# Finishing the output rows inside the expert stage instead of in a last stage

**Trace summary.** One profiled execution on the slowest core, in us unless ns is written; L12 is line 12 of the kernel. 1 busy time (PEld: TensorE's weight loads), 2 busy tenths in 40 slices (PEclk: granted clock), 3 DMA queues, 4 the chain that ended last, 5 costly groups with the idle time before them and its releaser, 6 DMA issues.

```text
span 5530.0 us, 81297 instructions
## 1 busy us (share of the span) xinstructions
PE 4300.2 (78%) x25352; PEld 2458.1 (44%) x25352; DVE 2989.3 (54%) x5283; ACT 2322.0 (42%) x5098; POOL 1843.1 (33%) x2098
## 2 busy tenths in 40 slices
PE   4878777877777887778777787777859999999950
PEld 2444434443444443444444344434435666666630
DVE  4466666666666666766556666666552222222224
ACT  3654444444545444444445454444412333333320
POOL 1344444444444444444434344444430000000026
PEclk9888888888988888988889888888979999999975
DMA  9100000000000000000000000000004222222249
GB/s 292 30 28 20 22 23 21 20 24 25 20 21 28 21 22 23 20 21 28 21 21 20 24 24 21 24 21 20 20 24 133 67 72 84 84 80 77 84 136 346
DMA packets 269887, 291.95 MB, mean 53 GB/s; under 512 B 22416, under 2 KB 259024, under 8 KB 269392
## 3 DMA queue, kind: packets, MB, share of 16 engines
q1 hardware_dynamic: 257104, 252.01, 14.6%
q0 software_dynamic: 12288, 33.83, 1.7%
HBM read 142.27 MB, written 143.52 MB: 52 GB/s over the span
## 4 chain that ended last, share of the span: by engine, by line
PE 42%; DVE 25%; issue 11%; ACT 8%; POOL 5%; DMA 2%; ACTq 0%; POOLq 0%; DVEq 0%; SPq 0%
PE work L847 13%; PE work L1081 10%; PE score L1070 8%; ACT probs_all L1166 4%; PE work L922 3%; PE score L895 3%; PE work L1070 2%; DVE tmp L1663 2%; POOL probs_all L750 2%; DVE ropetmps L1413 2%; DVE rot L1419 1%; PE work L876 1%; DVE stats L1393 1%; DVE rot L1417 1%; POOL probs_all L757 1%
## 5 line engine op out<-in xcount | busy, mean ns | idle before, releaser
L1166 ACT ACTIVATE probs_all<-score 128x384 f32<-128x384 f32 (+2 forms) x2560 | 1120.8, 504 | 1682.0 <-PE score L895 1680.3
L750 POOL TENSOR_SCALAR_AFFINE_SELECT probs_all<-probs_all 128x512 f32<-128x512 f32 x1024 | 700.8, 685 | 2177.2 <-ACT probs_all L1166 2176.1
L922 PE MATMUL work<-probs_all,v_sb 128*32 128x192 f32 (+4 forms) x8192 | 683.8, 403 | 90.4 <-POOL probs_all L757 56.4
L895 PE MATMUL score<-qT,kT 64*128 64x384 f16 (+2 forms) x2560 | 576.0, 362 | 228.5 <-ACT probs_all L1166 221.5
L1004 PE MATMUL work<-zT,bT 128*128 128x512 f32 x512 | 300.3, 729 | 287.4 <-DVE xT L1512 287.4
L895 PEld LDWEIGHTS score<-qT,kT 64*128 64x128 f16 x2560 | 155.6, 94 | 744.0 <-ACT probs_all L1166 397.6
L807 POOL DMA_INDIRECT x_in<-gated,idx x32 | 33.8, 1057 | 1215.9 <-DMA gated<-attn 1203.5
L757 POOL TENSOR_SCALAR_AFFINE_SELECT probs_all<-probs_all 128x512 f32<-128x512 f32 (+1 forms) x512 | 370.3, 723 | 66.2
L922 PEld LDWEIGHTS work<-probs_all,v_sb 128*32 128x32 f32 x8192 | 168.3, 111 | 321.8 <-issue 203.6
L1707 DVE TENSOR_SCALAR probs_all<-score 128x512 f32<-128x512 f32 x80 | 55.4, 692 | 469.0 <-PE score L1070 469.0
L1460 DVE RECIPROCAL rden<-work 128x16 f32<-128x16 f32 x256 | 64.0, 250 | 450.8 <-PE work L930 450.8
(11 more groups left out here) (244 smaller groups left out, 8061.2 us busy)
## 6 DMA issues: line engine op xcount, KB each, us to landing
slots<-zeros SPq DMA_DIRECT2D x72, 520.0 KB, 9.2
gated<-x SPq DMA_DIRECT2D x36, 512.0 KB, 3.0
x_in<-in_x SPq DMA_DIRECT2D x32, 512.0 KB, 4.1
x<-in_x SPq DMA_DIRECT2D x32, 512.0 KB, 3.8
kept_x<-x SPq DMA_DIRECT2D x32, 512.0 KB, 2.9
kept_s<-s_out SPq DMA_DIRECT2D x32, 512.0 KB, 3.1
xn<-slots SPq DMA_DIRECT2D x20, 520.0 KB, 3.8
qk<-slots SPq DMA_DIRECT2D x20, 520.0 KB, 3.9
```

The source lines that it names most:

```text
L750: tri = pool.affine_select(out=pr[:, :, 0:P], in_=pr[:, :, 0:P], compare_op=ALU.is_ge, fill=0.0, base=0, pattern=[[0, GH], [1, P]], channe ...
L895: mm(score[c % 3][:, 0:heads * w].rearrange("p (h w) -> p h w", h=heads), kT[kind][rows_, kb, g // 2, :], qT[kind][rows_, at:at + heads, k ...
L922: last = mm(bank(name)[32 * j:32 * j + 32, kb * P:kb * P + w], v_sb[2 if kind else b][:, kb, 2 * (g // 2) + j % 2, :], pr[:, j, :], start= ...
L1166: f(pr[:, h0:h0 + 2 * heads - 1:2, :], score[chunk % 3][:, 0:heads * w].rearrange("p (h w) -> p h w", h=heads), ACT.Exp, scale=HD ** -0.5) ...
```

**Starting point.**

| | before |
|---|---|
| median of 3 runs (lowest, highest) | 5539.37 us (5538.62, 5540.93) |
| profiled execution: time | 5531.82 us |
| profiled execution: span | 5530.0 us |
| PE busy over the span | 4300.2 us (78%) |
| VectorE (DVE) busy | 2989.3 us (54%) |
| GpSimd (POOL) busy | 1843.1 us (33%) |
| DMA rate from 4700 to 5200 us (expert stage) | 82 GB/s, DMA engines 26% busy |
| DMA rate from 5400 to 5530 us (last stage) | 346 GB/s, DMA engines fully busy |

**Task.**

```python
def _L1_ffn_ref(x, Wr, W1, W2):          # 8 experts, D = 256, 1024 hidden
    ...
    kept = pos < cap
    flat = idx * cap + jnp.minimum(pos, cap - 1)
    disp = jnp.zeros((E * cap, D), t.dtype).at[flat].add(t * kept[:, None])
    ein = disp.reshape(E, cap, D)
    h = jax.nn.relu(jnp.einsum('ecd,edf->ecf', ein, W1))
    eout = jnp.einsum('ecf,efd->ecd', h, W2).reshape(E * cap, D)
    comb = jnp.where(kept[:, None], eout[flat], t)
    factor = jnp.where(kept, pmax, jnp.ones_like(pmax))
    return (comb * factor[:, None]).reshape(B, S, D)

xn = _layernorm(x, axis=-1)
s = _L1_attn_ref(xn, ...)
g = _silu(_L1_ffn_ref(xn, L1_ffn_Wr, L1_ffn_W1, L1_ffn_W2))
x = x + s * g
return x
```

**Modification.** Every row in `slots` now also carries its token's number (in column D + 1; zero where a slot is empty). In each expert step VectorE turns these numbers into two index lists: where to gather `kept_x` and `kept_s` from (an empty slot takes row 0), and where in the output to write (an empty slot gets a number beyond the output, which the bounds check drops). GpSimd gathers the 512 rows of both, VectorE forms `x + s * g` for slot rows and plain rows, and GpSimd scatters them to the output. Plain rows get `kept_x` and `kept_s` by direct loads. `gated` and the last stage are gone. The ticks that order the first stage are written as one table, with the same values; SyncE's queue in that stage is written as part of the pipeline.

```diff
-        gated = nc.dram_tensor("gated", [NSLOT + NTOK, D], F32, kind="Internal").ap()
...
-        end_x1 = [xn[0], xn[1], x2[1], tmp[2]]
-        end_g = [x_in, x2[0], x1, attn]
+        slot_x1, slot_s = [xn[0], xn[1]], [s_out, gate[0]]
...
@@ SyncE, expert stage
                     if j < PLAIN_STEPS:
                         if came(d, 2):
-                            sp.wait_ge(plain_stored.sems[j % 2], plain_stored.at(d - 2, j % 2))
-                        sp.dma_start(plain[j % 2][:, :, :], plain_rows(slots, d)).then_inc(plain_loaded.sems[j % 2], 16)
-                    if came(n, 2):
-                        store_rows(n - 2, nb)
-                    if j:
-                        store_plain(d - 1, 1 - j % 2)
...
+                            sp.wait_ge(plain_scattered.sems[j % 2], plain_scattered.at(d - 2, j % 2))
+                        alone(sp)
+                        for dst, src in ((plain[j % 2][:, :, :], plain_rows(slots, d)), (plain_x1[j % 2][:, :, :], rows(kept_x, d)),
+                                         (plain_s[j % 2][:, :, :], rows(kept_s, d)),
+                                         (idx[j % 2][:, :], kept_idx[bass.ds(d * P, P), :])):
+                            sp.dma_start(dst, src).then_inc(plain_loaded.sems[j % 2], 16)
...
@@ GpSimd, after the first stage
-            def gather(s, b):
-                pool.wait_ge(end_loaded.sems[b], end_loaded.at(s, b))
-                if came(s, DEEP):
-                    pool.wait_ge(out_stored.sems[b], out_stored.at(s - DEEP, b))
+            def scatter(rows_, to, done):
                 alone(pool)
                 for t in range(T):
                     pool.indirect_dma_start(
-                        end_g[b][:, t, :], None, gated[:, :],
-                        bass.IndirectOffsetOnAxis(ap=idx[b][:, t:t + 1], axis=0)).then_inc(end_gathered.sems[b], 16)
-            sequences(pool, gather)
+                        out[:, :], bass.IndirectOffsetOnAxis(ap=to[:, t:t + 1], axis=0), rows_[:, t, :], None,
+                        bounds_check=NTOK - 1, oob_is_err=False).then_inc(done, 16)
+
+            def scatter_slot(n, nb, j):
+                pool.wait_ge(slot_final.sem, slot_final.at(n))
+                scatter(rows_out[nb], slot_to[j], slot_scattered.sems[nb])
+
+            def scatter_plain(d, db):
+                pool.wait_ge(plain_final.sem, plain_final.at(d))
+                scatter(plain[db], plain_to[db], plain_scattered.sems[db])
+
+            def expert(e, b):
+                for j in range(STEPS):
+                    n, nb, d = e * STEPS + j, (b * STEPS + j) % 2, e * PLAIN_STEPS + j
+                    pool.wait_ge(slot_index.sem, slot_index.at(n))
+                    if came(n, 2):
+                        pool.wait_ge(slot_final.sem, slot_final.at(n - 2))
+                    alone(pool)
+                    for dst, src in ((slot_x1[nb], kept_x), (slot_s[nb], kept_s)):
+                        for t in range(T):
+                            pool.indirect_dma_start(
+                                dst[:, t, :], None, src[:, :],
+                                bass.IndirectOffsetOnAxis(ap=slot_from[j][:, t:t + 1], axis=0)).then_inc(slot_gathered.sems[nb], 16)
+                    if came(n):
+                        scatter_slot(n - 1, 1 - nb, (j - 1) % STEPS)
+                    if j < PLAIN_STEPS:
+                        scatter_plain(d, j % 2)
+            experts(pool, expert)
+            scatter_slot(E * STEPS - 1, (E * STEPS - 1) % 2, STEPS - 1)
...
@@ ScalarE, before it writes rows_out
-                                act.wait_ge(rows_stored.sems[nb], rows_stored.at(n - 2, nb))
+                                act.wait_ge(slot_scattered.sems[nb], slot_scattered.at(n - 2, nb))
...
@@ VectorE
-                tt(xn2[:, :, D], sc[:, PM], sc[:, NK], ALU.add).then_inc(route_ready.sem, 1)
+                chained(vb, tt(xn2[:, :, D], sc[:, PM], sc[:, NK], ALU.add), wait=False)
+                ts(xn2[:, :, D + 1], tokid[:, :], -float(S), None, ALU.add).then_inc(route_ready.sem, 1)
...
+            def find_tokens(n, nb, j):
+
+                token = rows_in[nb][:, :, D + 1]
+                v.wait_ge(rows_loaded.sems[nb], rows_loaded.at(n, nb))
+                if came(n):
+                    v.wait_ge(slot_index.sem, slot_index.at(n - 1))
+                if came(n, STEPS):
+                    v.wait_ge(slot_scattered.sems[1 - nb], slot_scattered.at(n - STEPS, 1 - nb))
+                ts(sc[:, EID], token, 0.5, None, ALU.is_lt).then_inc(vi, 1)
+                ts(slot_from[j][:, :], token, -float(NSLOT), 0.0, ALU.add, ALU.max).then_inc(vi, 1)
+                v.wait_ge(vi, vi_at(n, 2))
+                tt(sc[:, EID], sc[:, EID], sc[:, NOWHERE], ALU.mult).then_inc(vi, 1)
+                v.wait_ge(vi, vi_at(n, 3))
+                stt(slot_to[j][:, :], token, -float(NSLOT), sc[:, EID], ALU.add, ALU.add).then_inc(slot_index.sem, 1)
...
             def gate_rows(n, nb, d, db):
...
+                if slot:
+                    v.wait_ge(slot_gathered.sems[nb], slot_gathered.at(n - 1, nb))
+                    v.wait_ge(slot_gated.sem, slot_gated.at(n - 1))
+                    tt(rows_out[nb][:, :, :], rows_out[nb][:, :, :], slot_s[nb][:, :, :], ALU.mult).then_inc(slot_scaled.sem, 1)
+                if plain_:
+                    v.wait_ge(plain_gated.sem, plain_gated.at(d))
+                    tt(plain[db][:, :, :], plain[db][:, :, :], plain_s[db][:, :, :], ALU.mult).then_inc(plain_scaled.sem, 1)
+                if slot:
+                    v.wait_ge(slot_scaled.sem, slot_scaled.at(n - 1))
+                    tt(rows_out[nb][:, :, :], rows_out[nb][:, :, :], slot_x1[nb][:, :, :], ALU.add).then_inc(slot_final.sem, 1)
+                if plain_:
+                    v.wait_ge(plain_index.sem, plain_index.at(d))
+                    v.wait_ge(plain_scaled.sem, plain_scaled.at(d))
+                    tt(plain[db][:, :, :], plain[db][:, :, :], plain_x1[db][:, :, :], ALU.add).then_inc(plain_final.sem, 1)
...
                     if j < STEPS - 1:
                         take_rowsT(n + 1, 1 - nb)
+                        find_tokens(n + 1, 1 - nb, j + 1)
+                    if j < PLAIN_STEPS:
+                        find_plain(d, j % 2)
                     gate_rows(n, 1 - nb, d if j < PLAIN_STEPS else None, j % 2)
...
-            def last_part(s, b):
-                v.wait_ge(end_loaded.sems[b], end_loaded.at(s, b))
-                v.wait_ge(end_gathered.sems[b], end_gathered.at(s, b))
-                tt(end_g[b][:, :, :], end_g[b][:, :, :], end_s[b][:, :, :], ALU.mult).then_inc(end_multiplied.sem, 1)
-                v.wait_ge(end_multiplied.sem, end_multiplied.at(s))
-                tt(end_g[b][:, :, :], end_g[b][:, :, :], end_x1[b][:, :, :], ALU.add).then_inc(out_ready.sem, 1)
-            sequences(v, last_part)
```

**Effect.** Run time went down by 3.2%.

The kernel with the change took 5363.22 us (median of 4 runs, 5358.16 to 5367.02); the kernel before 5538.99 us (5535.97 to 5540.93). The ratio is 0.9683, 95% interval 0.9666 to 0.9699: 176 us, or 3.2%, faster.

A forecast was written before the change was run, and what follows sets the result against it. The prediction took TensorE to set the pace in the expert stage, at 28.8 us a step. From 5539.4 it took 181 us for the removed last stage and added 4 us of small costs: 5362 us, range 5346 to 5398.

The forecast's parts named there:

- The last stage is the gain: After TensorE's last matmul group: removing the 199 us stage where TensorE does nothing ends the span near 5349, 181 us less.
- The moved work is hidden under TensorE: Expert stage: added VectorE (some 6 us), GpSimd and DMA (about 145 GB/s) work fits under a 28.8 us step.
- GpSimd is tight at 19 to 28 us a step: Expert step: 15.2 indirect transfers in the mean, 1.25 to 1.85 us each, fit inside 28.8 us.
- The way to the slower side: Expert stage: 2.3 us transfers need 35 us a step, TensorE waits, about 5610 us; slower by over 0.2%: chance 0.05.
- The tail of 18.3 us: Behind the last matmul (5330.7): gating, two products, four scatters, 3.2 us landing; end near 5349.
- The 4 us for the first stage and for waits between experts: First stage and between experts: one more small VectorE operation per sequence and some waits add 4 us.

**Why the prediction was right.**

The prediction said 5362 us, 181 us from the last stage less 4 us of small costs; measured were 5363.2 us. Point by point:

- **The last stage is the gain: right, and it is the main cause of the 176 us.** In the kernel before, 199.3 us pass between TensorE's last matmul and the end; after the change it is 25.5 us. The difference, 173.8 us, is the measured 176 us within the spread of executions. With that stage simply left out of the kernel before, it took 5347.2 us, which is the floor; the change is 16 us above it, as much as its longer tail (25.5 against 9.7 us) explains.
- **The moved work is hidden under TensorE: right.** From the first to the last down-projection group the 39 steps took 1136.06 us before and 1135.91 us after, at full granted clock (2.4 GHz) in both. VectorE's four products took 5 us out of a gap of 10.14 us; GpSimd's transfers found an engine that had done nothing in this stage; DMA went from 82 to 129 GB/s (forecast about 145) where the last stage had reached 346 GB/s.
- **GpSimd is tight at 19 to 28 us a step: right that it fits, and nearer the low end.** An issue takes 1.00 us in the mean and 0.30 us pass to the next: with 15.2 transfers a step that is 15.2 x 1.30 = 19.8 us of 28.8. Adding transfers to the step goes past the edge: with eight more the kernel took 5457.0 us and with twelve more 5638.9 us, GpSimd issuing without a pause at 1.35 to 1.38 us each. A step of 28.8 us holds about 21 of them; the change needs 15.2.
- **The way to the slower side, 2.3 us per transfer from bounds checks and repeated rows: not met.** Most bounds-checked scatters took 0.98 us to issue and most gathers 0.95 us, so neither the bounds check nor the repeated row of empty slots costs GpSimd more than some hundredths of a us. The rest of that mechanism is real, as the added transfers show: when GpSimd falls behind, TensorE waits for scatters to land, through ScalarE (with eight more, 274 us of such waits in 1000 us) and through the loads that SyncE issues behind them.
- **The tail of 18.3 us was the step that failed.** The terms up to the last issue were right (gating 6.2 us, two products, four issues; from the last matmul to the last issue's end 14.5 us, predicted about 15.3). The landing took 1.2 us, not 3.2: the 3.2 us count from the start of an issue but were added to the end of the last one (counted alike, this landing took 2.1 us), and these last four scatters moved no row. The term that was missing is GpSimd's closing drain, 9.0 us, which the kernel before had hidden under its last outputs and which now nothing covers. With the closing waits moved to SyncE the drain still ended 8.9 us after the last issue. The tail measured 25.5 us, 7 us over the prediction.
- **The 4 us for the first stage and for waits between experts: not found.** The first stage of the change put alone into the kernel before gave a ratio of 1.0003 (0.9992 to 1.0015, which is 4 us less to 8 us more), and the expert stage did not grow. So 4 us can't be told from nothing. If they are nothing, the two misses, 7 us too few and 4 us too many, nearly cancel. That the forecast came within 2 us is in part luck.

The Trainium skill, page "DMA: Bandwidth & Descriptors", section "SWDGE vs HWDGE vs iDMA", says that for transfers issued from GpSimd a core of that engine computes the descriptors in software. The trace agrees, as far as it goes: GpSimd is occupied for 0.95 to 0.98 us by each transfer of 128 rows, and with added transfers it issues without a pause, at 1.35 to 1.38 us each, while the DMA engines are busy for about 55%.

**What to carry to other kernels.**

A stage at the end in which the busiest engine idles is worth nearly its full length if its work can be put beneath that engine; read the gap of each other engine within one step (10.14 us on VectorE, all of GpSimd here) and price the work against it. For indirect transfers the price is GpSimd's issue, here 1.3 us for 128 rows, 1.35 to 1.38 us with VectorE at work beside it, or about 21 in a step of 28.8 us; that bound came before any of bytes. When an engine becomes the last to finish, look up what its queue does at the block's end: it may have been hidden so far.

**What the runs showed of the hardware that was not expected.**

- GpSimd's drain at the end of the block took 9.0 us after the change, 8.6 us without the last scatter, 7.3 and 4.6 us in the kernels with added transfers. Counted from the end of the last issue, it ended 10.7, 10.0, 8.8 and 6.6 us later in these four, 8.9 us later with the closing waits moved to SyncE, and 4.0 us later in the kernel before. SyncE's took 7 ns, ScalarE's 1.1 us. With the third stage left out, where GpSimd had been done since the first stage, it took 3.8 us. What sets the length within 3.8 to 9 us stays open.
- With eight more transfers a step, an indirect transfer's issue on GpSimd took 1.52 us in the mean (up to 2.04) while VectorE multiplied or added two tiles of 128x1024 floats, and 0.96 us with nothing on VectorE. That VectorE causes it is read from the overlap; no run takes these operations away. The Trainium skill, page "SBUF — State Buffer", section "Who interferes with whom", says that a VectorE operation with two operands in SBUF can hold up a GpSimd operation that reads SBUF; the slower issues fit that. The same section says that a probe saw no transfer stalled by a `tensor_tensor`; the 1.52 us differ from that, and the measurement decides. By the section "SBUF: two separate sides" of the same page, VectorE's faster modes that use two ports should lock out descriptor writing too. Here the 37 issues that overlapped a one-operand operation on 128x1024 floats (0.69 us, so 1.5 elements per ns in each partition), some of them small index operations as well, took 1.07 us in the mean, up to 1.33, and that operation itself up to 0.86 us: a hold-up, but a smaller one.
- The last 512 slot rows are empty for these inputs. Their four scatters moved 192 packets, all under 512 bytes and 0.00 MB together, and still took the full 0.98 us each to issue: dropped rows save bytes, not GpSimd's time.
